# A mixture-of-experts kernel: router selection stage and first expert, with early weight splits, added matmuls and reordered comparisons

**Profile.** One profiled execution on the slowest core, in us unless ns is written; L12 is line 12 of the kernel. 1 busy time (PEld: TensorE's weight loads), 2 busy tenths in 40 slices (PEclk: granted clock), 3 DMA queues, 4 the chain that ended last, 5 costly groups with the idle time before them and its releaser, 6 DMA issues. The chain is left out here.

```text
span 1477.8 us, 40640 instructions
## 1 busy us (share of the span) xinstructions
PE 1197.8 (81%) x17686; PEld 901.1 (61%) x17686; DVE 1038.9 (70%) x2274; ACT 717.6 (49%) x1218; POOL 380.8 (26%) x367
## 2 busy tenths in 40 slices
PE   4898999989989989999999861212999999999800
PEld 1465665666667656666666651212989999899700
DVE  5657877876877877788778535766666676666478
ACT  1344455446535544644554422423665756657326
POOL 4001001001100100110011113005576766766322
PEclk8999999999999999999999855555999999999955
DMA  4111221212122121212211104303465646656285
GB/s 118 30 46 30 61 59 47 61 45 59 50 61 60 47 61 45 59 49 61 59 48 45 34 31 162 158 29 102 108 166 139 182 128 167 166 138 177 28 278 185
DMA packets 96034, 132.24 MB, mean 89 GB/s; under 512 B 12912, under 2 KB 75504, under 8 KB 95344
## 3 DMA queue, kind: packets, MB, share of 16 engines
q1 hardware_dynamic: 72432, 91.09, 21.3%
q0 software_dynamic: 14912, 30.16, 8.3%
q10 hardware_dynamic: 8512, 8.39, 1.6%
HBM read 77.43 MB, written 35.39 MB: 76 GB/s over the span
## 5 line engine op out<-in xcount | busy, mean ns | idle before, releaser
L623 POOL TENSOR_TENSOR yrs<-yvar,neghalf 128x8 f32<-128x8 f32 x32 | 53.8, 1698 | 523.3 <-DVE yvar L916 523.3
L307 PEld LDWEIGHTS LV<-R,K 64*32 64x32 f32 x9728 | 107.2, 108 | 93.1 <-issue 49.1
L1576 PE MATMUL YB<-w2h,hh 128*128 128x256 f32 x512 | 145.1, 283 | 0.0
L307 PE MATMUL LV<-R,K 64*32 64x32 f32 x9728 | 120.7, 202 | 28.8 <-DVE K L878 15.8
L1576 PE MATMUL YB<-w2h,hl 128*128 128x256 f32 x512 | 143.9, 281 | 0.0
L1576 PE MATMUL YB<-w2l,hh 128*128 128x256 f32 x512 | 143.9, 281 | 0.0
L1357 POOL DMA_INDIRECT tmp_acc<-yg,tokadd x64 | 116.6, 1822 | 45.7 <-DVE yg L1483 27.1
L1465 DVE TENSOR_TENSOR hl<-hid,hh 128x512 fp32r<-128x512 f32 x128 | 85.8, 690 | 53.2 <-ACT hh L1413 53.2
L838 DVE SCALAR_TENSOR_TENSOR mix<-FB,cols,xx 128x512 f32<-128x512 f32 x160 | 112.4, 744 | 15.2 <-PE FB L356 14.7
L1564 PE MATMUL HB<-xh,w1h 128*128 128x512 f32 x256 | 100.9, 394 | 1.7 <-DVE xl L1453 1.7
L1564 PE MATMUL HB<-xl,w1h 128*128 128x512 f32 x256 | 100.6, 393 | 0.0
(11 more groups left out here) (244 smaller groups left out, 2896.3 us busy)
## 6 DMA issues: line engine op xcount, KB each, us to landing
fw<-in_fc1T SPq DMA_DIRECT2D x16, 1024.0 KB, 7.2
fw<-in_fc2T SPq DMA_DIRECT2D x16, 1024.0 KB, 11.2
tmp_table<-table SPq DMA_DIRECT2D x16, 544.0 KB, 4.7
tmp_acc<-zeros POOLq DMA_DIRECT2D x4, 2080.0 KB, 18.3
xT<-in_xT SPq DMA_DIRECT2D x16, 512.0 KB, 3.8
loras<-lora_h SPq DMA_DIRECT2D x128, 64.0 KB, 2.0
loras<-lora_l SPq DMA_DIRECT2D x128, 64.0 KB, 2.0
xtok<-in_x SPq DMA_DIRECT2D x16, 512.0 KB, 3.9
```

Source lines behind the costliest of these rows:

```text
L307: ins = mm(LV[s0:s0 + w, par, o:o + w], k[i, hp, t0 + s0:t0 + s0 + w], r[i, hp, t0 + tt:t0 + tt + w], start=True, stop=True, tile_position ...
L623: me.did(g.tensor_tensor(yrs[:, j, :], yvar[:, j, :], neghalf[:, :], ALU.pow), "tail", f"yr{j}")
L1576: ins = mm(YB[j // 2][:, half:half + C], h_[:, f, slots], w[:, f, :], start=(f == 0 and i == 0 and j % 2 == 0), stop=(f == FT - 1 and i == 2),
```

**Starting point.**

- median of 3 runs: 1483.8 us (1480.33 to 1493.29)
- the profiled execution: 1479.51 us, span 1477.8 us
- TensorE busy (PE): 1197.8 us, 81%
- VectorE busy (DVE): 1038.9 us, 70%
- ScalarE busy (ACT): 717.6 us, 49%
- GpSimd busy (POOL): 380.8 us, 26%
- mean granted TensorE clock: 0.902

**Reference program.**

```python
x = _layernorm(x + attn(x))                    # RWKV-6 mixing, x is 16 x 512 x 256
# _L0_ffn_ref, experts choose tokens: 8192 tokens, 16 experts, 512 tokens each
logits = xn @ router_weight.T + router_bias    # 8192 x 16
_, idx = jax.lax.top_k(logits.T, top_k)        # the 512 best tokens of each expert
xe = xn[idx]
h = jnp.einsum('ecd,efd->ecf', xe, fc1_weight) + fc1_bias[:, None, :]   # 256 -> 1024
h = jax.nn.gelu(h, approximate=False)
y = jnp.einsum('ecf,edf->ecd', h, fc2_weight) + fc2_bias[:, None, :]    # 1024 -> 256
output = zeros.at[flat_idx].add(y * gates)     # and gate_sums likewise, then a division
x = _layernorm(x + output)
```

**Change tried.** It does seven things. The zero fill of the accumulator moves from GpSimd's queue to SyncE's, with one row of zeros (128x260) broadcast instead of a quarter of the accumulator (128x4160). The loads of biases and first weights wait until the logits have landed. Stage B's TensorE runs 24 matmuls of 512 columns ahead of the rounds and 5 after each round's sums (`keep_clock`), whose output nothing reads. Two masks and two copies move from ahead of the rounds into rounds 1 to 4 (`later`). The first expert's weights are split in stage B: high parts on ScalarE after its last count, low parts on VectorE after `ends`, before it waits for `ends_in`; stage C's own splits for expert 0 become waits or empty instructions. Stage C's TensorE runs 75 matmuls of 512 columns ahead of `front(0)`. The comparisons for experts 4 to 15 (`tiles(4, E)`) become `tiles(4, 8)` behind `gates(0)` and `tiles(8, E)` in the turn of expert 3.

```diff
--- before.py
+++ after.py
@@ -993,7 +993,7 @@
             return ctx.enter_context(nc.semaphore(name))
 
         CLEAR = 4
-        zeros = sb("zeros", [P, NT * ARow // P // CLEAR])
+        zeros = sb("zeros", [P, ARow])
         acc_zero, acc_zeroed = sem("acc_zero"), sem("acc_zeroed")
         L = sb("L", [P, ST])
         ones = sb("ones", [P, ST])
@@ -1037,6 +1037,9 @@
         offs = sb("offs", [P, 1])
         cnt3 = sb("cnt3", [P, 1])
         offs3 = sb("offs3", [P, 1])
+        busy = sb("busy", [P, 512], F32R)
+        PW = ctx.enter_context(nc.psum_tensor("PW", [P, 512], F32))
+        busy_ready = sem("busy_ready")
         PT = ctx.enter_context(nc.psum_tensor("PT", [P, 512], F32))
         PG = ctx.enter_context(nc.psum_tensor("PG", [P, 512], F32))
         PE2 = ctx.enter_context(nc.psum_tensor("PE2", [P, 512], F32))
@@ -1044,6 +1047,7 @@
         logits_in, iotas, groups_ready = sem("logits_in"), sem("iotas"), sem("groups_ready")
         counted, counted_act, summed = sem("counted"), sem("counted_act"), sem("summed")
         chain, cand_ready = sem("chain"), sem("cand_ready")
+        first_high, first_low = sem("first_high"), sem("first_low")
         low_split, low_ready, fills = sem("low_split"), sem("low_ready"), sem("fills")
         ends_ready, ends_out, ends_in, cum_out = sem("ends_ready"), sem("ends_out"), sem("ends_in"), sem("cum_out")
         block = ctx.enter_context(nc.Block())
@@ -1057,9 +1061,17 @@
         def _(sp):
             sp.dma_start(L[:, :], io["logitsT"].rearrange("e (s t) -> (e s) t", t=ST)).then_inc(logits_in, 16)
 
+            sp.wait_ge(logits_in, 16)
             sp.dma_start(keep["b1"][:, :, :], io["b1"]).then_inc(keep["b1_in"], 16)
             load_w1(sp, io, keep, 0)
             load_w2(sp, io, keep, 0)
+            sp.wait_ge(acc_zero, 1)
+            acc = io["acc"].rearrange("(n p) d -> p n d", p=P)
+            w = TILES // CLEAR
+            for j in range(CLEAR):
+                sp.dma_start(acc[:, j * w:(j + 1) * w, :],
+                             zeros[:, :].rearrange("p (n d) -> p n d", n=1).broadcast_to([P, w, ARow])).then_inc(acc_zeroed, 16)
+            sp.wait_ge(acc_zeroed, 16 * CLEAR)
             sp.wait_ge(ends_ready, 1)
             sp.dma_start(io["ends"].rearrange("o (p t) -> (o p) t", p=P), ends[:, :]).then_inc(ends_out, 16)
             sp.dma_start(io["cum"].rearrange("(p t) j -> p (t j)", p=P), cum[:, :]).then_inc(cum_out, 16)
@@ -1084,31 +1096,38 @@
             g.iota(slot_i[:, :], pattern=[[P, G]], base=0, channel_multiplier=1).then_inc(iotas, 1)
             g.iota(eoff_i[:, :], pattern=[[TILES, E], [0, G]], base=0, channel_multiplier=0).then_inc(iotas, 1)
             g.memset(zeros[:, :], 0.0).then_inc(acc_zero, 1)
-            pool.wait_ge(acc_zero, 1)
-            acc = io["acc"].rearrange("(p n) d -> p (n d)", p=P)
-            w = zeros.shape[1]
-            for j in range(CLEAR):
-                pool.dma_start(acc[:, j * w:(j + 1) * w], zeros[:, :]).then_inc(acc_zeroed, 16)
             pool.wait_ge(low_split, 1)
             g.tensor_scalar(low[:, :], low_i[:, :], 2.0 ** -16, None, ALU.mult).then_inc(low_ready, 1)
             g.memset(ones[:, :], 1.0).then_inc(fills, 1)
             g.memset(keep["tile"][:, E * G:], 0.0).then_inc(fills, 1)
             g.memset(keep["cumrow"][:, E * G:], 0.0).then_inc(fills, 1)
-            pool.wait_ge(acc_zeroed, 16 * CLEAR)
 
         @block.scalar
         def _(act):
             a = nc.scalar
+            a.activation(busy[:, :], keep["x2all"][:, 0:2, :].rearrange("p c d -> p (c d)"), ACT.Copy).then_inc(busy_ready, 1)
             for r in range(ROUNDS):
                 act.wait_ge(cand_ready, r + 1)
                 a.activation(signs_half[:, :], keys(r)[:, ST // 2:], ACT.Sign, bias=cand[:, 2:3], scale=-1.0,
                              accum_out=scnt[:, 0:1])
                 a.activation(signs[:, :], keys(r)[:, :], ACT.Sign, bias=cand[:, 3:4], scale=-1.0,
                              accum_out=scnt[:, 1:2]).then_inc(counted_act, 1)
+            act.wait_ge(keep["w1_in"], 16)
+            a.activation(keep["w1h"][:, :, :], keep["fw1"][:, :, :], ACT.Copy).then_inc(first_high, 1)
+            act.wait_ge(keep["w2_in"], 16)
+            a.activation(keep["w2h"][:, :, :], keep["fw2"][:, :, :], ACT.Copy).then_inc(first_high, 1)
 
         @block.tensor
         def _(pe):
             mm = nc.tensor.matmul
+
+            def keep_clock(n):
+
+                for _ in range(n):
+                    mm(PW[:, :], busy[:, 0:P], busy[:, :], start=True, stop=True)
+
+            pe.wait_ge(busy_ready, 1)
+            keep_clock(24)
             pe.wait_ge(groups_ready, 1)
             pe.wait_ge(fills, 7)
             for r in range(ROUNDS):
@@ -1117,6 +1136,7 @@
                 pe.wait_ge(counted_act, r + 1)
                 mm(PT[:, 1:3], minus_half[:, :], scnt[:, :], start=False, stop=True,
                    skip_group_check=True).then_inc(summed, 1)
+                keep_clock(5)
             pe.wait_ge(counted, ROUNDS + 1)
             mm(PG[:, 0:2], group[:, :], cnt2[:, :], start=True, stop=True).then_inc(summed, 1)
             mm(PE2[:, 0:2], before[:, :], cnt2[:, :], start=True, stop=True).then_inc(summed, 1)
@@ -1149,13 +1169,20 @@
             link(v.tensor_scalar(gp[:, :], gi[:, :], 3, None, ALU.logical_shift_right))
             link(v.tensor_scalar(eq[:, 0:P].bitcast(I32), gj[:, :], 3, None, ALU.logical_shift_right))
             link(v.tensor_tensor(group[:, :], gp[:, :], eq[:, 0:P].bitcast(I32), ALU.is_equal))
-            link(v.tensor_tensor(before[:, :], gi[:, :], gj[:, :], ALU.is_lt))
-            link(v.tensor_tensor(before[:, :], before[:, :], group[:, :], ALU.mult))
             link(v.tensor_scalar(minus_half[:, :], group[:, :], -0.5, None, ALU.mult))
             v.engine_nop().then_inc(groups_ready, 1)
-            dve.wait_ge(iotas, 4)
-            link(v.tensor_copy(keep["slot"][:, :], slot_i[:, :]))
-            link(v.tensor_copy(eoff[:, :], eoff_i[:, :]))
+
+            def later(r):
+
+                if r == 1:
+                    link(v.tensor_tensor(before[:, :], gi[:, :], gj[:, :], ALU.is_lt))
+                elif r == 2:
+                    link(v.tensor_tensor(before[:, :], before[:, :], group[:, :], ALU.mult))
+                elif r == 3:
+                    dve.wait_ge(iotas, 4)
+                    link(v.tensor_copy(keep["slot"][:, :], slot_i[:, :]))
+                elif r == 4:
+                    link(v.tensor_copy(eoff[:, :], eoff_i[:, :]))
 
             dve.wait_ge(logits_in, 16)
             raw = L[:, :].bitcast(I32)
@@ -1179,6 +1206,7 @@
                     if r % DIGITS < DIGITS - 1:
                         link(v.scalar_tensor_tensor(ahead[:, :], mult[:, :], steps[r + 1], base[:, :],
                                                     ALU.mult, ALU.add))
+                later(r)
                 dve.wait_ge(summed, r + 1)
                 link(v.scalar_tensor_tensor(over[:, :], PT[:, 0:3], 1.0, enough[:, :], ALU.mult, ALU.is_ge,
                                             accum_out=digit[:, :]))
@@ -1217,6 +1245,11 @@
             link(v.tensor_tensor_scan(cum[:, :], ones[:, :], sel[:, :], offs3[:, :], ALU.mult, ALU.add))
             v.tensor_copy(ends[:, :], cum[:, :].rearrange("p (t j) -> p t j", j=P)[:, :, P - 1]).then_inc(ends_ready, 1)
 
+            for k, n in enumerate(("1", "2")):
+                dve.wait_ge(first_high, k + 1)
+                v.tensor_tensor(keep[f"w{n}l"][:, :, :], keep[f"fw{n}"][:, :, :], keep[f"w{n}h"][:, :, :].bitcast(F32),
+                                ALU.subtract).then_inc(first_low, 1)
+            dve.wait_ge(first_low, 2)
             dve.wait_ge(ends_in, 16)
             for ins in slot_tiles(nc, keep, 0, 1):
                 link(ins)
@@ -1290,8 +1323,7 @@
         tokall = sb("tokall", [P, (E + 2) * G], I32)
         tokadd = sb("tokadd", [P, G], I32)
         xg = sb("xg", [P, G, ROW])
-        w1h, w1l = sb("w1h", [P, HP, FF], F32R), sb("w1l", [P, HP, FF], F32R)
-        w2h, w2l = sb("w2h", [P, FT, C], F32R), sb("w2l", [P, FT, C], F32R)
+        w1h, w1l, w2h, w2l = keep["w1h"], keep["w1l"], keep["w2h"], keep["w2l"]
         xh, xl = sb("xh", [P, HP, CAP], F32R), sb("xl", [P, HP, CAP], F32R)
         gate = sb("gate", [P, G])
         gateall = sb("gateall", [P, (E + 2) * G])
@@ -1397,12 +1429,12 @@
             def high1(e):
                 me.arrived(w1_in, 16 * (e + 1))
                 me.need("pe", "back", f"h{FT-1}", e - 1)
-                me.did(a.activation(w1h[:, :, :], w1[:, :, :], ACT.Copy), "split1", "w1h")
+                me.did(a.activation(w1h[:, :, :], w1[:, :, :], ACT.Copy) if e else act.wait_ge(w1_in, 16), "split1", "w1h")
 
             def high2(e):
                 me.arrived(w2_in, 16 * (e + 1))
                 me.need("pe", "back", f"y{G-1}", e - 1)
-                me.did(a.activation(w2h[:, :, :], w2[:, :, :], ACT.Copy), "split2", "w2h")
```

(20 more changed lines are left out.)

**After the run.** The kernel now needs 0.66% more time.

| | before | after |
|---|---|---|
| median of 11 runs each | 1491.49 us | 1499.96 us |
| lowest, highest | 1480.33, 1503.34 us | 1487.33, 1505.61 us |
| ratio, 95% interval | | 1.0066 (1.0041 to 1.0092) |
| the profiled execution, its span | 1479.51, 1477.8 us | 1504.9, 1503.2 us |

A forecast was written before the change was run, and what follows sets the result against it. The prediction took the kernel to be bound by latency where the change acts, a chain over engines from logits to the first expert's matmuls. Gains of 2.5 + 5 + 5 + 1 - 1 = 12.5 us gave 1471 us, range 1463 to 1479.

The forecast's parts named there:

- the comparisons of experts 8 to 15: Stage C's loop: they enter its steady part, where VectorE has slack, at 1 us lost.
- the rounds of stage B: Stage B: count sums at 2.4 GHz instead of 1.2 would save 8 us over 16 rounds; 5 us counted.
- the 75 matmuls ahead of the first expert: Start of stage C: they may end 1 to 2 us after the rows come, leaving a net gain of 1 us.
- The 2 us counted for the high clock: First expert in stage C: its matmuls run at the high level about 4.4 us earlier, worth 2 us.
- five matmuls at the low level: Stage B's rounds: the five extra take about 2.1 us, inside TensorE's 2.5 us gap, and cost little.
- the head: Ahead of stage B's rounds: VectorE's 3.81 us copy shrinks to 0.3 us with the short zero fill; 2.5 us counted.
- the rows: First expert's gathers: two row gathers shrink to 0.95 us, 4.1 us, plus 0.9 us for one count gather.
- The strongest way to a slower kernel: Zero fill still running on the ends' queue holds them back some 27 us, giving 1498 us; given little chance.

**Why the prediction was wrong.**

It forecast 1471 us, 12.8 us below the 1483.8 us known then, and the kernel became 9.8 us slower. The main cause is the step that put the comparisons of experts 8 to 15 into "stage C's steady part, where VectorE has slack" at a cost of 1 us. Moved alone into the kernel before, they made it 0.81% (0.50 to 1.12%) slower, 12 us. Two further steps failed: 5 us were counted for the rounds of stage B, which gained nothing, and the 75 matmuls ahead of the first expert, which were to end 1 to 2 us behind the rows, ended about 8 us behind them. Times below that are counted "from the load" start at the issue of the logits' load that opens stage B, and each is read from one profiled execution. A turn is one pass of stage C's loop over the experts.

**The comparisons.** A busy share of 70% says how much slack there is on average, not how much can be taken at once. VectorE's longest idle gap in a turn was 2.7 us (its wait for TensorE ahead of the bias adds), and GpSimd's 4.5 us. The piece was 4.8 us. It delayed VectorE's split of the second weights and all of its part behind it, and the delay didn't drain. Before the change, the two splits of a turn together stretched one of GpSimd's operations, a scatter-add, to 2.6 us from 1.6. In the slipped turns the second split stretched a row gather to 2.5 to 3.0 us from 0.95, and the first split a count gather to 1.9 to 2.8 us from 1.0, so some 3 us a turn in place of 1 us. GpSimd issues twelve gathers and scatter-adds a turn, one behind the other; VectorE needs the gathered count rows, and GpSimd's next row gathers need what VectorE makes of them. Such turns took 23.3 to 25.7 us, 24 to 25 in most, against 23.1 us before, and the kernel stayed in them: 384.2 us from first to last product instead of 371.0. With the piece put back ahead of the loop in the changed kernel this was 374.0 us, and the ratio to the kernel before fell from 1.0066 to 1.0026. With the same work cut into four pieces in the kernel before, every turn took 23.1 us and the ratio was 0.9991 (0.9965 to 1.0017). That the piece in one turn starts the slow turns, and that its size does it, is shown by these runs. That the stretched gathers are what keeps them slow is read from the waits and wasn't tested by a run.

**The 75 matmuls.** The prediction had them "end 1 to 2 us after the rows come". They stand behind a wait for the identity matrix of the transposes, which GpSimd makes after its four count gathers, so they started 6.6 us behind the first expert's `idx` (the index that the count gathers need) and lasted 18.76 us. The first expert's rows could have been transposed about 8 us earlier. With the 75 left out of the changed kernel, the first product came 109.23 us from the load instead of 116.43 us. So instead of a net gain of 1 us they cost, in the traces, 7.2 us of the 8.6 us by which the row gathers were issued earlier, and the end moved by 8.3 us (582.2 to 573.9). The times don't confirm this size: leaving them out took the ratio from 1.0066 to 1.0056, and with the piece of comparisons back ahead of the loop from 1.0026 to 0.9998, each with a spread of some 0.33%, where 8 us would be 0.55%. That they delay the first expert is shown; how much of it reaches the end stays open. The 2 us counted for the high clock behind them came in part. In the changed kernel only the first product was slow (0.47 us), and the first turn took 15.1 us against 16.6 without the 75. With the piece ahead of the loop, the clock was low again at the first product: nine products took 0.47 to 0.63 us, where the last 61 of the 75 had taken 0.4, and the stretch from first to last product was 374.02 us with the 75 and 374.05 us without.

**The rounds.** 5 us were counted for sums of the counts at TensorE's high clock level, with five extra matmuls a round to keep it there. They did not keep it: the sums were fast in the first round alone (0.35 us each), then 0.59 us as before, and the rounds stayed 3.53 us apart. In that first round it was 0.61 us from the start of the sums to the operation that reads them, and 1.02 us in the kernel before; by an estimate from these two, 16 rounds at the high level would have given 6.6 us. So the price of the clock was about right, and that it would hold was wrong. The part that held was that five matmuls at the low level (2.48 us, 2.1 forecast) fit into the gap, so they cost nothing either.

**The head and the rows.** These held. For the head, the work ahead of the first round, 2.5 us were forecast, and the first candidates came 3.05 us earlier. Two row gathers of 3.04 and 2.94 us were to shrink to 0.95 us each and did; with the count gathers and the splits this gained 5.8 us between the first `idx` and the last row gather, against 5 us forecast. With the 75 matmuls left out and the piece back ahead of the loop, the first product came 5.9 us earlier than in the kernel before.

**A term that was missing.** The split weights moved to another place in on-chip memory. In the kernel before, that alone made the turns 23.4 us instead of 23.1, and first to last product 376.2 us instead of 371.0; in the times it was 1.0023 (0.9995 to 1.0051), not told apart from no loss. In the changed kernel with the 75 matmuls out and the piece back ahead of the loop, the turns are 23.3 us and the stretch is 374.0 us, 3.0 us longer than before the change, so some 2 us came back by something that wasn't looked for. The 3.0 us take back half of the 5.9 us, and that kernel timed the same as the one before, 0.9998 (0.9972 to 1.0024).

**The zero fill.** The strongest way to a slower kernel was said to be the zero fill of the accumulator, still running on the queue that sends the ends. It did not hold them back. In the changed kernel SyncE issued its last piece by 947.8 us, the median piece landed 19.4 us behind its issue, and the ends went out at 1002.12 us, 0.25 us behind the start of their copy. The two steps by which time was lost stood in the sum, as a loss of 1 us and a net gain of 1 us, and not among the dangers.

The terms from the traces, from the load to the end: 8.1 us won up to the first product (117.31 - 109.23, the latter without the 75 matmuls), 7.2 us lost to the 75 matmuls, 10.2 us lost to the slipped turns (384.2 - 374.0), 3.0 us lost in turns that didn't slip (374.0 - 371.0), for which placement is the one cause found, and 0.4 us in the last stage. That makes a loss of 12.7 us; the traces show 582.2 - 569.4 = 12.8 us, and the times 9.8 us (6 to 14).

**What to carry to other kernels.**

Before work is moved into a steady loop, compare the longest single piece with the longest idle gap that the engine has in one turn, and cut the piece to fit; an average share of idle time doesn't say this, and a turn that has slipped may stay slipped. Here pieces of 1.6 us fitted beside a gap of 2.7 us and one of 4.8 us didn't; where the limit lies between them wasn't measured. Matmuls that only keep a clock stand in TensorE's order like any other: find the last wait ahead of them, add their length, and compare that with the time at which the real operand lands. When a change moves tensors to other addresses, check the spacing of matmuls that it didn't touch.

**What the runs showed of the hardware.**

A VectorE operation with two operands in on-chip memory held up GpSimd's issue of a gather that began behind it, and a reduction didn't. In the changed kernel without the 75 matmuls and with the comparisons in one piece ahead of the loop, the first row gather begins 0.09 us behind the comparison (start, length):

```profile
1016.31 3.35 DVE L1267 TENSOR_TENSOR tile_cmp<-allends,slot 128x3072 f32<-128x3072 f32 x1
1016.40 4.11 POOL L1382 DMA_INDIRECT xg<-tmp_table,tok  x1 [3.34 <-DVE idx L1466]
...
1019.70 3.35 DVE L1268 TENSOR_REDUCE tile<-tile_cmp 128x48 f32<-128x3072 f32 x1
1020.80 0.95 POOL L1382 DMA_INDIRECT xg<-tmp_table,tok  x1 [0.30 <-issue]
```

The gather's issue ends 0.85 us after the comparison does, about its own length alone; the next runs beside the reduction at 0.95 us. Which of the two began first decides. In all eight traces of stage C, 71 row and count gathers began 0.08 us or more behind the start of a weight split or a comparison of over 1.2 us, and each ended 0.81 to 0.86 us behind its end. One that began 0.03 us or less behind the split, or ahead of it, was not held up by it, as this one in the kernel before:

```profile
1001.65 2.34 DVE L1488 TENSOR_TENSOR w1l<-fw,w1h 128x2048 fp32r<-128x2048 f32 x1
1001.67 0.98 POOL L1342 DMA_INDIRECT crow<-tmp_cum,idx  x1 [0.30 <-issue]
```

The Trainium skill, "SBUF — State Buffer", section "Who interferes with whom", says that a VectorE instruction with two inputs in SBUF contends with GpSimd instructions that read SBUF and that a reduction never does, and this trace agrees on both. The same section infers that descriptor generation isn't stalled by such a two-input operation; here it was, 4.11 us instead of 0.95, and the measurement decides.

The clock did not follow the busy share alone. Over the rounds TensorE was busy for 25.58 of 30 us and stayed at 0.50, the 1.2 GHz level, while it rose during the 24 back-to-back matmuls ahead of them (8.14 us in all; the sums behind took 0.35 us). It was low again at the second round's sums (0.59 us at 933.98), before which TensorE had idled 1.82 us.

The same matmuls on the same shapes, the products with the first weights, followed one another at 0.227 us in the kernel before and at 0.234 us with only the place of the split weights, and of the tensors shifted with them, changed: 3%.
